# Graph kernel: the order of GpSimd's three edge gathers, with the degree gather put first

## What was changed

GpSimd's calls are put in the order degrees, XS, XD instead of XS, degrees, XD; the wait for the written node table now stands ahead of all three. VectorE's wait for XS moves ahead of `out_rows`. The eight PSUM banks are named as slices of one tensor instead of four; addresses and accesses stay.

```diff
@@ -139,8 +139,9 @@
-        pairs = [ctx.enter_context(nc.psum_tensor(f"banks{2 * i}{2 * i + 1}", [P, 1024], F32)) for i in range(4)]
-        bank = [pairs[i // 2][:, (i % 2) * 512:(i % 2 + 1) * 512] for i in range(8)]
+        psum = ctx.enter_context(nc.psum_tensor("banks", [P, 8 * 512], F32))
+        bank = [psum[:, i * 512:(i + 1) * 512] for i in range(8)]
+        pairs = [psum[:, i * 1024:(i + 1) * 1024] for i in range(4)]
@@ -688,9 +689,9 @@
             pool.wait_ge(s_ids, 1)
-            gather_edges(pool, x[:, :], xsi, XS, D, s_xs)
             pool.wait_ge(s_ntw, 16 * HA_CH)
             gather_edges(pool, nt_d[:, :], srci, S, 4, s_ns)
+            gather_edges(pool, x[:, :], xsi, XS, D, s_xs)
             gather_edges(pool, x[:, :], xdi, XD, D, s_xd)
@@ -1627,8 +1628,8 @@
+            dve.wait_ge(s_xs, 16 * T)
             out_rows(srcf, t1w[:, 0:T], osi)
-            dve.wait_ge(s_xs, 16 * T)
             st.seq(V.tensor_tensor(Y3, XS3, bc3(c2[:, :], D), ALU.mult))
```

## The computation

```python
x = -0.0005121 + 1.001 * jax.random.normal(..., (100000, 32), jnp.float32)
src = jax.random.randint(..., (25000,), 0, 100000, jnp.int32)
dst = jnp.minimum((100000 * jax.random.uniform(..., (25000,)) ** 2.0).astype(jnp.int32), 99999)
...
def _L0_gnn_ref(feat, src, dst):
    ones = jnp.ones(src.shape[0], dtype=feat.dtype)
    out_deg = jax.ops.segment_sum(ones, src, num_segments=n)
    in_deg = jax.ops.segment_sum(ones, dst, num_segments=n)
    src_norm = jnp.clip(out_deg, 1.0, None) ** (-0.5)
    dst_norm = jnp.clip(in_deg, 1.0, None) ** (-0.5)
    feat0 = feat
    def step(f, _):
        f = f * src_norm[:, None]
        agg = jax.ops.segment_sum(f[src], dst, num_segments=n)
        f = agg * dst_norm[:, None]
        f = (1.0 - ALPHA) * f + ALPHA * feat0
        return (f, None)
    feat, _ = jax.lax.scan(step, feat, None, length=K)    # K = 10
    return feat
...
x = _layernorm(x + _L0_gnn_ref(x, src, dst), axis=-1)
x = _layernorm(x + _L1_gnn_ref(x, edge_index, ...), axis=-1)
x = _layernorm(x + _L2_gnn_ref(x, ..., src, dst, edge_type_86), axis=-1)
x = _layernorm(x + _L3_gnn_ref(x, edge_weight, edge_index, 100000), axis=-1)
```

## Where the time went without the edit

| | |
|---|---|
| median of 3 runs | 3658.82 us (3657.34 to 3677.53) |
| the profiled execution's own time, and its span | 3659.29 us, 3657.2 us |
| busy: DVE, POOL, PE, ACT | 56%, 48%, 16%, 16% |
| histogram's one-hots on VectorE, first and last | 28.7 to 452 us |
| POOL: gather of XS ends | 273 us |
| POOL: gather of the degrees starts | 476.2 us, 202.8 us after the last of XS |
| node stage on VectorE | 483 to 838 us |
| POOL: gather of XD | 760 to 1020 us |
| rank loop: first one-hot, last count product | 875.5 to 1147 us |
| VectorE first reads XS (L1632) | 1198.0 us |
| DMA engines' busy share, 40 to 60 and 60 to 80 us | 1.01, 0.80 |

### Its profile

The page is one execution under the profiler, slowest core; times in us unless marked ns, Lnnn a source line. Parts: engine busy times, 40 slices in busy tenths (PEclk is TensorE's granted clock), DMA queues, the critical chain, the costliest instruction groups (busy, mean ns, idle before and its releaser), DMA issues.

```text
span 3657.2 us, 24646 instructions
## 1 busy us (share of the span) xinstructions
PE 575.2 (16%) x3578; PEld 346.0 (9%) x3578; DVE 2056.3 (56%) x3756; ACT 574.2 (16%) x1342; POOL 1760.9 (48%) x1893
## 2 busy tenths in 40 slices
PE   1116700001164000000001121320133333000000
PEld 0003300000043000000001101210011111000000
DVE  2005778884058745554689465049554456767562
ACT  1006801110022000000001101331232222000000
POOL 6770067777710143555466773660334433243675
PEclk7558955555587555555555555555555555555555
DMA  5000022221000111222111100020000000110000
GB/s 174 13 13 0 0 75 72 71 81 24 13 2 0 42 11 18 25 25 21 47 45 44 45 10 4 3 73 5 4 4 5 5 4 4 39 7 4 8 10 7
DMA packets 78885, 96.52 MB, mean 26 GB/s; under 512 B 45888, under 2 KB 70640, under 8 KB 76920
## 3 DMA queue, kind: packets, MB, share of 16 engines
q0 software_dynamic: 53664, 20.91, 5.9%
q1 hardware_dynamic: 25176, 75.21, 5.5%
HBM read 38.06 MB, written 60.81 MB: 27 GB/s over the span
## 4 chain that ended last, share of the span: by engine, by line
DVE 31%; issue 25%; another core or an unknown queue 9%; POOL 7%; PE 5%; ACT 4%; DMA 3%; DVEq 2%; ACTq 1%; POOLq 0%; SPq 0%
POOL ring L724 3%; POOL cring L465 2%; DVE YW L1187 1%; DMA cring<-sums_by_list,cidx 1%; PE banks L2585 1%; PE banks L2535 1%; DVE YW L1016 1%; DVE YW L1022 1%; DVE roots L1017 1%; DVE roots L1023 1%; DVE roots L1013 1%; DVE SW L1307 1%; ACT xw L2302 1%; PE banks L2542 1%
## 5 line engine op out<-in xcount | busy, mean ns | idle before, releaser
L490 POOL DMA_INDIRECT SW<-node_table,srci x196 | 220.8, 1127 | 265.7 <-DMA node_table<-RB 202.8
L481 POOL DMA_INDIRECT out_dram<-ring,ridx x196 | 205.0, 1046 | 180.4 <-DVE ridx L2081 121.5
L844 POOL DMA_INDIRECT out_dram<-z4w,oidx x98 | 96.3, 982 | 393.4 <-ACT oidx L2341 363.8
L947 DVE TENSOR_SCALAR YW<-YW,b_d 128x784 f16<-128x784 f16 x196 | 83.5, 426 | 286.0 <-remote 207.0
L490 POOL DMA_INDIRECT XD<-in_x_dram,xdi x196 | 197.4, 1007 | 62.7 <-issue 62.7
L490 POOL DMA_INDIRECT XS<-in_x_dram,xsi x196 | 187.4, 956 | 81.7 <-issue 62.3
L2374 PE MATMUL banks<-YW 128*128 128x392 f16 x784 | 159.7, 358 | 266.5 <-issue 192.8
L465 POOL DMA_INDIRECT cring<-sums_by_edge,cidx x56 | 52.9, 945 | 270.8 <-DVE cidx L1498 248.8
L465 POOL DMA_INDIRECT cring<-sums_by_list,cidx x128 | 123.8, 968 | 120.3 <-issue 79.3
L2139 ACT ACT_TABLE_LOAD x42 | 53.9, 1283 | 677.3 <-DVEq L1002 637.9
L2456 PE MATMUL banks<-tl,dcar 128*128 128x32 f32 (+1 forms) x14 | 4.4, 404 | 839.1 <-DVEq L1297 653.8
(11 more groups left out here) (615 smaller groups left out, 3479.6 us busy)
## 6 DMA issues: line engine op xcount, KB each, us to landing
nx<-in_x_dram SPq DMA_DIRECT2D x10, 625.0 KB
YW<-in_x_dram SPq DMA_DIRECT2D x10, 625.0 KB
out_dram<-nx SPq DMA_DIRECT2D x10, 625.0 KB
out_dram<-YW SPq DMA_DIRECT2D x10, 625.0 KB
sums_by_list<-RB SPq DMA_DIRECT2D x2, 1800.0 KB
sums_by_edge<-RB SPq DMA_DIRECT2D x1, 3528.0 KB, 9.8
sums_by_list<-RB SPq DMA_DIRECT2D x2, 1600.0 KB
XS<-in_x_dram,xsi POOLq DMA_INDIRECT x196
```

The costliest lines, as they stand in the source:

```text
L481: pool.indirect_dma_start(out=table, out_offset=off, in_=ring_row(h, j, w), in_offset=None, bounds_check=limit, oob_is_err=False).then_inc ...
L490: pool.indirect_dma_start(out=dest[:, t * w:(t + 1) * w], out_offset=None, in_=table, in_offset=bass.IndirectOffsetOnAxis(ap=idx[:, t:t + ...
L844: pool.indirect_dma_start(out=out[:, :], out_offset=bass.IndirectOffsetOnAxis(ap=oidx[:, b, t:t + 1], axis=0), in_=oring[b][:, t * D:(t + ...
L947: V.tensor_scalar(oh_lo[0][:, j, :], iota_w, col(b_d), None, ALU.is_equal)
```

## Forecast, written ahead of the run

Up to the rank counting, GpSimd's three gathers and their effect on other engines were taken as the bound. Queues drained 36 us later, less 14 us for batches done in the longer crawl: 22 us slower, 3681 us, range 3655 to 3712.

## Measured

The edit cost 0.83% of the run time.

| | before | after |
|---|---|---|
| median of 13 runs each | 3660.58 us (3651.37 to 3682.50) | 3694.55 us (3678.38 to 3709.01) |
| ratio | | 1.0083, 95% interval 1.0061 to 1.0105 |
| profiled execution, span | 3659.29 us, 3657.2 us | 3682.22 us, 3680.4 us |
| last one-hot of the histogram | 452 us | 213.2 us |
| degree gather starts | 476.2 us | 238.3 us |

The kernel became 34 us slower by the medians, 23 us by the two profiled executions. The histogram ended 239 us earlier and the rank loop 22 us later. The part behind the rank loop took the same: 3657.2 - 1148.6 = 2508.6 us before, 3680.4 - 1170.5 = 2509.9 us after.

A forecast was written before the change was run, and what follows sets the result against it.

The forecast's parts named there:

- The histogram is held by the gather.: Histogram loop: 16 matmuls in 50 us beside the source-feature gather, 214 after it; without it 196 steps need about 183 us.
- The 25 us that the forecast added for the start-up zero writes: Histogram start: zero writes filling the DMA engines from 40 to 80 us may hold the loop, some 25 us more.
- Three gathers in a row take 283.7 + 260 + 247 = 791 us.: GpSimd's degree, source and destination gathers run back to back, so GpSimd is done near 1056 instead of 1020 us.
- The queues drain 16 us later.: Behind GpSimd's last gather: done near 1056 us, with the queues drained near 1072 instead of 1037 us.
- the early start: Degree gather behind the histogram: forecast to start near 265 instead of 476 us.
- The longer crawl is worth 1.7 batches, 14 us.: Rank loop crawls 410 instead of 160 us, getting about 1.7 batches more done, each worth 8 us at full speed.
- The forecast's rival, nine batches in that time: Rank loop: the crawl is not steady and 9 of 14 batches get through in 410 us, giving 3630 us; no own chance.
- Its rival on the slow side: Histogram and rank loop: zero writes hold the histogram their full 40 us, the crawl gains nothing, 3705 us; no own chance.
- Behind the rank loop nothing moves.: After the rank loop: times stay the same; the earlier wait for source features is long met at 1198 us.
- the rows: Rank loop profile before: 3 matmuls in 50 us beside the destination gather, 160 in 40 us without; one batch in 150 us.

## Looking back

### Why the prediction was right, and where its steps were off

It forecast 3681 us, 22 us slower; 34 us slower was measured, inside its range of 3655 to 3712 us. The direction, the chain (an earlier table, a later end of the gathers, a longer crawl) and the net of the sum held. Three of its terms missed and cancelled, which was luck.

**The main cause.** The degree gather can start only when the histogram's table is written. Moving the source-feature gather from beside the histogram to behind the degrees brought the table forward by 238 us (the degree gather starts at 238.3 instead of 476.2 us) and put another 261 us of gather between the table and the end of the gathers. GpSimd was thus done 25 us later, at 1045.3 instead of 1020 us, and the rank loop, which crawls while GpSimd gathers, came back to full speed 35.5 us later. It had got through some more of its work by then, and ended 22 us later. That the end of the gathers sets the end of the rank loop is shown by one run: with the source-feature gather left out of the changed kernel the last gather instruction started 263 us earlier, and the loop ended 258 us earlier, at 912.1 us. The rest of the change costs nothing: one PSUM tensor and the earlier wait alone gave a ratio of 0.9986 (0.9968 to 1.0005).

**"The histogram is held by the gather."** Right: 215 matmuls in 50 us without it against 16 with it. The 25 us that the forecast added for the start-up zero writes were wrong. With the DMA engines 82% busy, 108 matmuls ran in 25 us. The histogram ended at 213 us, not 240, and the node stage at 598.6 us, not 627.

**"Three gathers in a row take 283.7 + 260 + 247 = 791 us."** Mis-sized: they took 807 us. The first two took 282.5 and 261 us, as forecast, and the destination features 263 us instead of 247. For long stretches, as from 965 to 1014 us, an instruction of theirs took 1.09 us or more instead of 0.95. Why is not settled.

**"The queues drain 16 us later."** The crawl outlasted the last gather instruction by about 27 us. What the forecast took for draining was not that: from 1050 to 1070 us the share of the DMA engines was 0.00 and the loop still crawled (10 matmuls), and in the kernel before it was so from 1025 to 1035 us (6 matmuls). What keeps it slow there is open. With the early start (-27), the longer gathers (+16) and this (+11) the loop was back at full speed at 1072 us, the very time forecast, by luck.

**"The longer crawl is worth 1.7 batches, 14 us."** Right. At full speed the rest of the loop took 1148.6 - 1036.5 = 112 us before and 1170.5 - 1072 = 98.5 us after. In 405 us beside the gathers the loop got through 80 of its 448 products (2.5 batches, against one in the 154 us of before). These matmuls, 32 a batch, are the products behind the counts and not the counts themselves, as the forecast had it; the working by batches stands all the same. The forecast's rival, nine batches in that time, did not come. Its rival on the slow side, zero writes that hold the histogram for 40 us and a crawl that gains nothing, was given as 3705 us; by its own terms it is 3659 + 36 + 15 = 3710.

**"Behind the rank loop nothing moves."** Right: 2508.6 and 2509.9 us in the two profiled executions. They account for 23 us of the 34 between the medians; where the other 11 lie is open. The profiled execution of the changed kernel was 12 us faster than its median, and no trace of a slower one was taken.

**What makes the loop crawl.** The forecast took the crawl from the rows and named no mechanism; it spoke of queues that drain. The runs narrow it down. With half the rows in each of the 196 DMAs, but as many packets, GpSimd's instruction took the same 1021 ns and the loop ended no earlier (1176.0 us against 1170.5). With 196 small DMAs from the Sync engine's queue, one each 1.6 us instead of 1.3, at nearly the same DMA share (0.07 against 0.08) and with more packets (144 a DMA against 32), the loop ran at full speed (428 matmuls in 50 us) and ended at 911.7 us. With GpSimd 93% busy on iotas TensorE issued 316 in 50 us. So it is neither the data, nor the load of the DMA engines, nor a busy GpSimd as such. What is left is GpSimd's stream of indirect DMAs, each as costly with 64 rows as with 128. Whether it is that they are indirect, that they go through GpSimd's queue or that many are issued without waiting is not shown: the Sync engine had one in flight at a time, and no run sent a stream of plain DMAs from GpSimd. On TensorE each matmul then stands 2.43 us behind the last, waiting for nothing that the profile shows. Whether its instructions arrive late is open. The Trainium skill, "Runtime: NRT & Kernel Launch", section "Instruction fetch mechanics", says that a sequencer fetches instructions through a DMA queue of its own and that a taken branch outside its window stalls on such a fetch. No run here shows such a stall: the profile counts the same 40 instruction packets before and after. Branches alone would not do, either: with the destination-feature gather held until the rank loop was over, VectorE's unrolled code beside that gather was slowed as well, to one operation of 0.3 us each 1.4 us, and took 100.4 us for what took 48.3 us with no gather beside it.

**The price of the crawl, separately.** With the destination-feature gather held until the rank loop was over, and nothing left out, the kernel took 3601.63 us where the kernel before took 3677.79 us in the same comparison. The loop ended at 911.4 us, although all three gathers were still made. The change had moved a gather from one loop that crawls to another; to gain, it has to stand beside neither. Even behind the rank loop it was not free, as the engines were slowed there too and the next gather had to wait for it.

### What to carry to other kernels

Two loops may crawl beside the same neighbour. Moving the neighbour from one to the other wins nothing if what it delays is the end of a chain on one in-order queue: add up that queue from the event that starts it to its last instruction, in both orders, and the difference (here 25 us later) forecasts more than the 239 us that the first loop gains. Look then for a stretch in which the neighbour hurts least: here the long f32 operations of the node stage (VectorE was 81% busy beside the degree gather), or behind the second loop, where it slowed the code by 52 us and the kernel still came out 76 us below the kernel before. When a sum comes out right, compare its terms with the trace all the same: here three were off by 27, 16 and 11 us.

### What the runs showed of the hardware

- A stream of GpSimd's indirect DMAs, one each 1.3 us, slows TensorE's issue in a loop from 418 matmuls in 50 us to 18 (36 in 100 us), and for 15 to 29 us after the last one, with the DMA engines idle. VectorE's unrolled code is slowed as well, to one operation of 0.3 us each 1.4 us. A stream of small DMAs from the Sync engine's queue, one in flight, one each 1.6 us (196 from 783 to 1099 us), does not.
- An indirect DMA of 64 rows costs GpSimd what one of 128 does, 1021 and 1020 ns.
- GpSimd's iotas slow VectorE, and TensorE's issue did not crawl beside them (316 matmuls in 50 us): f16 one-hots of 256 columns took 945 ns beside iotas and 281 ns alone. The Trainium skill, "SBUF — State Buffer", section "Who interferes with whom", has VectorE's two-port modes and GpSimd exclude each other for a whole instruction. If the one-hots run in such a mode, which no run here shows, one of the two waits; these numbers agree with that. In the gathers, where the same one-hots kept their 280 ns, nothing of it was seen.
